# Cross-attention with a two-expert feed-forward on one core: who normalises the attention outputs, and how the second layer norm's variance is formed

## What was changed

The turned outputs of both head groups now go to `a_bank` (segments 0 and 4), ScalarE copies them to `o_raw`, and GpSimd forms the reciprocal by a power of -1 and multiplies. VectorE's reciprocal and product go. The residual's addition also gives the row's sum; GpSimd makes minus the mean of it, ScalarE squares and sums, GpSimd forms the variance and its power; VectorE's two statistics operations go. The rounding of the weight blocks moves from ScalarE to GpSimd. `w_buf1` moves to the second stage's memory, so the 8 early loads into it are gone and the first down chunk is loaded as the second stage begins.

```diff
-        w_buf = [keep("w_buf0", ...), keep("w_buf1", ...)]
+        w_buf = [keep("w_buf0", ...)]
...
-        V_ORDER = [(s, j) for s in range(NQ) for j in range(NCH + (s in (0, 2, 4, 6)))]
-        A_ORDER = [(s, j) for s in range(NQ) for j in range(GH + (s in (1, 3, 5, 6)))]
+        V_ORDER = [(s, j) for s in range(NQ) for j in range(NCH + (s in (2, 4)))]
+        A_ORDER = [(s, j) for s in range(NQ) for j in range(GH + (s in (0, 1, 3, 4, 5, 6)))]
...   SyncE
-                if EARLY <= it < EARLY + 2 * PIECES:
+                if EARLY <= it < EARLY + PIECES:
...
+            for e in range(NE):
+                load_down_chunk(0, e)
             for e in range(NE):
                 load_up_chunk(1, e)
...   GpSimd
             def split_weights(it, w):
+                pool.wait_ge(a_read, a_through(it, 2 * w + 1, MORE))
+                wait(pool, w_stored[w], 16 * it)
+                pool.tensor_copy(w_parts[w][:, HI, :, :], w_raw[w][:, :, :]).then_inc(w_rounded[w], 1)
                 pool.wait_ge(w_rounded[w], it + 1)
...
+            def normalise(it, s, b, g):
+                pool.wait_ge(a_read, a_through(it, s, MORE))
+                pool.tensor_tensor(rsum[:, g, :, :], o_raw[:, g, :, :, DH],
+                                   minus[:, :].unsqueeze(2).to_broadcast([P, NCH, GH]), ALU.pow).then_inc(rsum_done[g], 1)
+                pool.wait_ge(rsum_done[g], b + 1)
+                if g == 0 and b > 0:
+                    pool.wait_ge(v_filled, v_through(b, 2, MORE))
+                pool.tensor_tensor(o_norm[...], o_raw[:, g, :, :, 0:DH], rsum[:, g, :, :]...,
+                    ALU.mult).then_inc(norm_done[g], 1)
...
                 if has(it):
                     values(it, it, 1, r)
+                if has(it - 1):
+                    normalise(it, 0, it - 1, 1)
                 if has(b):
                     power(rstd1[:, :], mv1[:, 1:2], ve1, mv1_done, ve1_done, rstd1_done, b)
...
+                if has(it - 1):
+                    pool.wait_ge(v_read, v_through(it, 2, MORE))
+                    pool.tensor_scalar(row[:, last, M:M + 1], sum2[:, :], -1.0 / M, 0.0, ALU.mult,
+                                       ALU.add).then_inc(mean2_done, 1)
...
-                    power(row[:, last, M + 1:M + 2], row[:, last, M + 1:M + 2], ve2, mv2_done, ve2_done, rstd2_done, it - 1)
...
+                if has(it - 1):
+                    pool.wait_ge(squares_done, it)
+                    pool.tensor_scalar(ve2[:, :], squares[:, :], 1.0 / M, EPS, ALU.mult, ALU.add).then_inc(ve2_done, 1)
+                    pool.wait_ge(ve2_done, it)
+                    pool.tensor_tensor(row[:, last, M + 1:M + 2], ve2[:, :], neghalf[:, :], ALU.pow).then_inc(rstd2_done, 1)
+                if has(it):
+                    normalise(it, 4, it, 0)
...   ScalarE
                     exps(it, s)
+                    if s == 0 and has(it - 1):
+                        take_turned(it, s, it - 1, 1)
+                    if s == 4 and has(it):
+                        take_turned(it, s, it, 0)
...
+                    if s == 4 and has(it - 1):
+                        sc.wait_ge(mean2_done, it)
+                        nc.scalar.activation(squared[:, :], row[:, last, 0:M], ACT.Square, bias=row[:, last, M:M + 1],
+                                             accum_out=squares[:, :]).then_inc(squares_done, 1)
...
-                    if (s == 2 or s == 5) and has(it):
-                        round_weights(it, {2: 1, 5: 3}[s])
...   TensorE
+                if s == 0 or s == 4:
+                    g = 1 if s == 0 else 0
+                    pe.wait_ge(o_moved[g], it + 1 - g)
+                    wait(pe, a_read, before)
+                    transposed(o_sb[:, g, :], bank, a_filled)
...
-                if s == 0:
-                    pe.wait_ge(o_moved[1], it)
-                    transposed(o_sb[:, 1, :], bank, v_filled)
                 if s == 2:
-                    pe.wait_ge(v_read, v_through(it, 0, MORE))
+                    pe.wait_ge(norm_done[0], it)
+                    pe.wait_ge(norm_done[1], it)
...
-                if s == 6:
-                    pe.wait_ge(o_moved[0], it + 1)
-                    transposed(o_sb[:, 0, :], bank, v_filled)
...   VectorE
-            def norm(it, s, b, g):
-                ... reciprocal(rsum, got[..., DH]); tensor_tensor(o_norm, got[..., 0:DH], rsum, mult)
...
-                nc.vector.tensor_tensor(row[:, r, 0:M], v_slot(it, 2, MORE)[0][:, :], x_res[:, :],
-                                        ALU.add).then_inc(v_read, 1)
-            def row_stats(it, b, r): ... bn_stats(stats2, row[:, r, 0:M])
-            def row_moments(b, r): ... bn_aggr(row[:, r, M:M + 2], stats2)
+                nc.vector.scalar_tensor_tensor(out=row[:, r, 0:M], in0=v_slot(it, 2, MORE)[0][:, :], scalar=1.0,
+                                               in1=x_res[:, :], op0=ALU.mult, op1=ALU.add,
+                                               accum_out=sum2[:, :]).then_inc(v_read, 1)
```

More of the change, by code:

```diff
@@ L102, in build_program @@
         single_base = keep("single_base", [1, 1], I32)
-        w_buf = [keep("w_buf0", [P, NE * NCH * 2 * KC * P], F32R), keep("w_buf1", [P, NE * NCH * 2 * KC * P], F32R)]
+        w_buf = [keep("w_buf0", [P, NE * NCH * 2 * KC * P], F32R)]
         inner = ExitStack()
@@ L125, in build_program @@
         o_norm = sb("o_norm", [P, NCH, D], F32)
-        rsum = sb("rsum", [P, NCH, GH], F32)
+        o_raw = sb("o_raw", [P, NG, NCH, GH, DH + 1], F32)
+        rsum = sb("rsum", [P, NG, NCH, GH], F32)
+        minus = sb("minus", [P, 1], F32)
         row = sb("row", [P, RING, ROW], F32)
@@ L134, in build_program @@
         bias1 = sb("bias1", [P, 1], F32)
-        stats2 = sb("stats2", [P, 6], F32)
+        sum2 = sb("sum2", [P, 1], F32)
+        squares = sb("squares", [P, 1], F32)
+        squared = sb("squared", [P, M], F32)
         ve2 = sb("ve2", [P, 1], F32)
@@ L162, in sb2 @@
             return second.enter_context(nc.sbuf_tensor(name, shape, dt))
-        w_buf.append(sb2("w_buf2", [P, NE * NCH * 2 * KC * P], F32R))
+        w_buf += [sb2("w_buf1", [P, NE * NCH * 2 * KC * P], F32R), sb2("w_buf2", [P, NE * NCH * 2 * KC * P], F32R)]
         rows_in = sb2("rows_in", [P, SINGLES + 2 * PER, ROW], F32)
@@ L216, in build_program @@
         o_moved = [sem("o_moved0"), sem("o_moved1")]
+        o_turned = [sem("o_turned0"), sem("o_turned1")]
         rsum_done = [sem("rsum_done0"), sem("rsum_done1")]
-        stats2_done, mv2_done, ve2_done, rstd2_done = (
-            sem(n) for n in ("stats2_done", "mv2_done", "ve2_done", "rstd2_done"))
+        norm_done = [sem("norm_done0"), sem("norm_done1")]
+        mean2_done, squares_done, ve2_done, rstd2_done = (
+            sem(n) for n in ("mean2_done", "squares_done", "ve2_done", "rstd2_done"))
         ldiff_done, one_done, front_done, back_done = (
@@ L278, in v_exists @@
         def v_exists(it, s, j):
-            return has(score_unit(it, s, j)[0]) if j < MORE else has(it + {0: -1, 2: -1, 4: 1, 6: 0}[s])
+            return has(score_unit(it, s, j)[0]) if j < MORE else has(it + {2: -1, 4: 1}[s])
         def a_exists(it, s, j):
-            return has(quad(it, s)[0]) if j < MORE else has(it + {1: 0, 3: 0, 5: 3, 6: -1}[s])
+            return has(quad(it, s)[0]) if j < MORE else has(it + {0: -1, 1: 0, 3: 0, 4: 0, 5: 3, 6: -1}[s])
         def filled(order, exists, it, place):
@@ L302, in v_slot @@
             n = V_ORDER.index((s, j))
-            return v_bank[n % len(v_bank)], filled(V_ORDER, v_exists, it, n - len(v_bank) + 1)
+            return v_bank[(it * len(V_ORDER) + n) % len(v_bank)], filled(V_ORDER, v_exists, it, n - len(v_bank) + 1)
         def a_slot(it, s, j):
             n = A_ORDER.index((s, j))
-            return a_bank[n % len(a_bank)], filled(A_ORDER, a_exists, it, n - len(a_bank) + 1)
+            return a_bank[(it * len(A_ORDER) + n) % len(a_bank)], filled(A_ORDER, a_exists, it, n - len(a_bank) + 1)
         def flip_of_quad(n):
@@ L372, in chunk_ready @@
             n = item % 3
-            eng.wait_ge(chunk_loaded[n], 16 * ((PIECES if n < 2 else NE) + item // 3 * NE))
+            eng.wait_ge(chunk_loaded[n], 16 * ((PIECES if n == 0 else NE) + item // 3 * NE))
         def members(q):
@@ L454, in step @@
                     store_weights(it, 1)
-                if EARLY <= it < EARLY + 2 * PIECES:
+                if EARLY <= it < EARLY + PIECES:
                     n = it - EARLY
[L458 to L465, removed]
+                    sp.wait_ge(w_stored[0], 16 * it)
+                    e, k = n // NCH, n % NCH
+                    sp.dma_start(up_chunk(w_buf[0])[:, e, k, :, :, :].rearrange("p w k n -> p (w k n)").bitcast(F32),
+                                 up_t[e, k]).then_inc(chunk_loaded[0], 16)
             def load_up_chunk(c, e):
@@ L565, in _ @@
             pool.memset(neghalf[:, :], -0.5).then_inc(const_ready, 1)
+            pool.memset(minus[:, :], -1.0).then_inc(const_ready, 1)
```

(53 more changed lines are left out.)

## The program it belongs to

```
# x, ctx: (32, 128, 512) float32; 8 heads of 16 rows; w_fc (2, 2048, 512), w_proj (2, 512, 2048)
q = layernorm(x).reshape(b * 8, 16, 512)        # rows of x are the channels, 512 positions
k = v = ctx.reshape(b * 8, 16, 512)
sm = softmax(einsum('bdm,bdn->bmn', q, k) / 4)  # 512 x 512 for each of 256 heads
x = x + einsum('bmn,bcn->bcm', sm, v).reshape(b, 128, 512)
f = layernorm(x); p = softmax(f @ w_router.T); e = argmax(p)      # two experts
h = f @ w_fc[e].T; a = square(where(h >= 0, h, 0.5 * h))
x = x + p[e] * (a @ w_proj[e].T)
```

## Where the time went without the edit

| | before |
|---|---|
| median of 3 runs | 1670.69 us |
| profiled execution, its own time | 1670.23 us |
| its span | 1668.5 us |
| busy in the span: TensorE / VectorE / ScalarE / GpSimd | 93% / 61% / 58% / 25% |
| busy in 400 to 500 us (first stage): the same four | 92.8 / 93.8 / 85.6 / 44.3 us of 100 |
| first stage | until about 870 us |
| second stage: 910 to 980 us | TensorE busy throughout |
| DMA moved in 880 to 890 us | 389 GB/s |

### One profiled run, no edit

How to read it: one execution, slowest core, us unless ns; L and a number is a source line. 1 busy time by engine, 2 the same in 40 slices (tenths; PEclk the granted TensorE clock), 3 DMA queues, 4 the chain that set the end, 5 groups by cost and what they waited for, 6 DMA issues and landing times. The chain is left out here.

```text
span 1668.5 us, 25126 instructions
## 1 busy us (share of the span) xinstructions
PE 1546.0 (93%) x8340; PEld 934.3 (56%) x8340; DVE 1019.2 (61%) x1885; ACT 960.1 (58%) x1815; POOL 409.0 (25%) x751
## 2 busy tenths in 40 slices
PE   4999999999999999999967999999999999999997
PEld 2433333333333333333326877888888888888885
DVE  6899999999999999999823233333332323333322
ACT  1688888888888888888752233333333333333332
POOL 4244444444444444445230001010000101010100
PEclk9999999999999999999998999999999999999999
DMA  4445545456565565564326757676676676666640
GB/s 146 136 136 186 166 162 181 154 180 199 161 213 181 171 211 174 193 209 155 118 82 233 292 203 278 206 213 211 181 236 188 205 213 207 209 212 182 212 139 26
DMA packets 156942, 306.92 MB, mean 184 GB/s; under 512 B 12240, under 2 KB 49104, under 8 KB 156048
## 3 DMA queue, kind: packets, MB, share of 16 engines
q1 hardware_dynamic: 151536, 288.21, 54.0%
q0 software_dynamic: 5280, 17.11, 2.6%
HBM read 202.18 MB, written 50.92 MB: 152 GB/s over the span
## 5 line engine op out<-in xcount | busy, mean ns | idle before, releaser
L1085 DVE TENSOR_REDUCE maxes<-v_bank 128x1 f32<-128x512 f32 x1024 | 646.9, 679 | 55.3 <-PE v_bank L847 52.9
L687 ACT ACTIVATE probs<-a_bank 128x512 f32<-128x512 f32 x1024 | 549.7, 611 | 124.3 <-PE a_bank L860 123.0
L847 PE MATMUL v_bank<-kst,qst 64*128 64x512 f32 x1024 | 406.7, 478 | 17.6 <-DMA qst<-pad_row 14.1
L860 PE MATMUL a_bank<-qst,kst 64*128 64x512 f32 x1024 | 397.4, 464 | 9.6 <-ACT probs L687 9.3
L860 PEld LDWEIGHTS a_bank<-qst,kst 64*128 64x128 f32 x1024 | 169.8, 185 | 311.5 <-ACT probs L687 236.8
L874 PE MATMUL o_bank<-probs,vt 128*32 128x512 f32 x2048 | 273.6, 605 | 51.3 <-ACT o_sb L754 50.8
L782 ACT ACTIVATE half_h<-v_bank 128x512 f32<-128x512 f32 x132 | 78.9, 598 | 382.1 <-PE v_bank L1002 334.2
L1244 DVE TENSOR_TENSOR leaky<-v_bank,half_h 128x512 f32<-128x512 f32 x132 | 91.3, 692 | 337.2 <-ACT half_h L782 337.1
L1018 PE MATMUL a_bank<-w_buf,act_t 128*128 128x512 f32 x864 | 223.6, 397 | 0.0
L667 POOL DMA_INDIRECT out<-rows_in x33 | 34.7, 1051 | 751.2 <-DVE rows_in L1268 746.1
L1002 PE MATMUL v_bank<-f_even,w_buf 128*128 128x512 f32 x768 | 189.4, 396 | 0.0
(11 more groups left out here) (117 smaller groups left out, 1481.2 us busy)
## 6 DMA issues: line engine op xcount, KB each, us to landing
w_buf<-up_t SPq DMA_DIRECT2D x120, 512.0 KB, 4.3
w_buf<-down_t SPq DMA_DIRECT2D x120, 512.0 KB, 4.4
kst<-kparts SPq DMA_DIRECT2D x96, 256.0 KB, 5.0
qst<-qparts SPq DMA_DIRECT2D x96, 256.0 KB
up_t<-w_parts SPq DMA_DIRECT2D x32, 512.0 KB, 2.9
down_t<-w_parts SPq DMA_DIRECT2D x32, 512.0 KB, 4.5
w_buf<-up_t SPq DMA_DIRECT2D x6, 2048.0 KB, 11.5
w_buf<-down_t SPq DMA_DIRECT2D x6, 2048.0 KB, 10.4
```

The lines of the kernel that those rows point to most:

```text
L687: nc.scalar.activation(probs[:, q % 4, j, :], a_slot(it, s, j)[0][:, :], ACT.Exp, scale=SCALE).then_inc(a_read, 1)
L847: nc.tensor.matmul(bank[:, :], qst[top:top + HALF, slot, hp, c * P:(c + 1) * P], kst[top:top + HALF, slot, hp, :], start=True, stop=True). ...
L860: nc.tensor.matmul(bank[:, :], kst[top:top + HALF, slot, hp, c * P:(c + 1) * P], qst[top:top + HALF, slot, hp, :], start=True, stop=True). ...
L1085: nc.vector.reduce_max(maxes[:, score_slot(r, s), n:n + 1], v_slot(it, s, j)[0][:, :], AX.X).then_inc(v_read, 1)
```

## Timing with the edit

New time over old: 1.0518, so slower.

| | before | after |
|---|---|---|
| median | 1670.41 us (4 runs) | 1755.65 us (4 runs, 1753.75 to 1759.91) |
| ratio | | 1.0518, 95% interval 1.0498 to 1.0538 |
| span of the profiled execution | 1668.5 us | 1754.8 us |
| second stage's first load of rows issued at | 878.06 us | 964.11 us |
| from there to the end | 790.4 us | 790.7 us |

The change costs 85 us (1755.65 - 1670.41), and the first stage loses all of them: the second begins 86.05 us later and takes as long as before.

A forecast was written before the change was run, and what follows sets the result against it. It took a first-stage loop of TensorE and ScalarE as the bound. 0.5 + 0.5 - 0.5, say 0.3 to 0.5 us over 33 iterations, gave 10 to 16 us more: 1680 us, range 1640 to 1730.

The forecast's parts named there:

- a loop of TensorE and ScalarE holds the pace: First stage, 25.4 us an iteration: products wait for the last exponential, next shifted scores for the product, ScalarE for them.
- credited 0.5 us an iteration for VectorE: First stage: VectorE loses about 2.2 us of work an iteration, mostly becoming more waiting; 0.5 us of it counted as gain.
- a bias 1 us late: GpSimd's normalisation ahead of the first layer norm's power: if 16 columns take about 2 us, ScalarE's scale arrives 1 us late.
- the halving: Of the scale's lateness of about 1 us at ScalarE, only half was charged: 0.5 us an iteration.
- its own first step: First stage: the pace is held by a loop of TensorE and ScalarE, with VectorE nearly full; no size of its own.
- The other case it named: GpSimd in the first stage: a power of 16 times 0.35 us would fill it, giving 1750 us or more; no separate chance.
- 0.5 us for ScalarE's copy and square at segment 4: ScalarE gains copy and square together ahead of the next exponentials, about 0.65 us each; 0.5 us of the loop charged.
- the second stage to take as long as before: Second stage should not move: loading 8 MB at 389 GB/s takes 21 us, within the time until the second chunk's use.

## Afterwards

### Why the prediction missed: a late bias, taken for half its price

The main cause of the 85 us is one wait. GpSimd's power of -1 over 16 columns takes 2.92 us and stands, with its product of 0.62 us, ahead of the small operations that give the first layer norm's bias; ScalarE, in its fixed order, sits 1.8 us an iteration until the bias comes, and TensorE behind it. The wait brings a second cost: in about every fourth iteration TensorE's clock falls behind it, about 11 us in all. With the bias formed ahead of the normalisation, and nothing else changed, the kernel took 1690.76 us instead of 1755.65. With a product of 0.22 us in the power's place it took 1686.49 us (one run). And the old kernel with nothing but such a power, unused, at that place took 1736.79 us instead of 1670.

- The prediction said that a loop of TensorE and ScalarE holds the pace and not VectorE, although VectorE was 94% busy. Right: VectorE lost 2.2 us an iteration, and its maxima wait longer instead (75.0 us in 400, against 21.5). It still credited 0.5 us an iteration for VectorE; no run shows it: with the late bias cured the iteration is 25.88 us against 25.45.
- It saw that the normalisation now stands ahead of the bias that ScalarE needs, and supposed 2 us for the power, a bias 1 us late, and charged half of that, 0.5 us. **This is the step that failed, by its size.** The power takes 2.92 us, the bias comes 1.8 us after ScalarE asks, and all of it counts: the time between the products of segments 2 and 3, where ScalarE waits, grows by 1.94 us. In the old kernel with the unused power added a wait of 1.85 us lengthened it by 1.98 us. The prediction gave no row for the halving, and its own first step has ScalarE in the loop that holds the pace. The other case it named, 16 times the 0.35 us that a power costs above a plain operation and a full GpSimd at 1750 us or more, has a time close to the measured one but not its mechanism: GpSimd was 66 to 71% busy, and still waited for others itself.
- It did not think of the clock. After the 1.67 us of idle TensorE the granted clock fell in about every fourth iteration to 0.51, the 1.2 GHz level, and such an iteration took 1.4 us more, about 11 us in all. The Trainium skill, TensorE: Matmul & The Clock Gate, section "What's actually happening", ties the granted clock to how busy the engine has lately been; the rows agree so far: where TensorE did not have this wait, in the old kernel and in the one with the other order, the granted clock was 1.00 from 100 to 860 us. Why most such waits left it there is open.
- It charged 0.5 us for ScalarE's copy and square at segment 4. The number is near by luck (0.35 us at segment 4 to 5, 0.19 us at 0 to 1), the reason is wrong. It also took each for 0.65 us; a copy takes 0.40 us, the square with its read of the sum 0.94 us. With the square taken away the iteration stayed at 27.82 us. With two one-column items added to the old kernel's ring of three banks it took 1690.18 us: the item's place in the ring makes the next segment's second score wait for the last exponential. This covers about what remains of the change once the bias is early (1690.76 us), but not item by item: with the early bias the iteration is 25.88 us against 26.02 with the two items, the drain 19.5 us against 14.9, and the second stage 788.0 us against 791.1. What moving the weights' rounding to GpSimd is worth by itself, and why the second stage is shorter there, is open.
- It expected the second stage to take as long as before. Right: 790.4 us before and 790.7 us after.
- For the engine's choice: the Trainium skill, GPSIMD Engine Reference, section "Engine selection", sends elementwise work to VectorE, with GpSimd about twice as slow for operations with two inputs. For the product the trace shows 0.62 against 0.42 us, for the reciprocal 2.92 us by a power against 0.25 us: the second ratio is what counted here.

In sum, the prediction had the wait on its list and at the right place, gave it 0.5 us an iteration, 16 us in all, where it cost 1.94 us an iteration and, with the clock that fell behind it, 65 us in all, and so closed its range at 1730 us.

### What to carry to other kernels

Work moved to an engine with much idle time still costs whole when it lands ahead of something small that the limiting loop needs: look for the nearest consumer of what stands behind the new work, and take the time from its request to its delivery, undivided. An operation whose cost per column isn't in the trace belongs behind whatever is urgent; here the order of two calls on GpSimd was worth 65 us. And count the places of a ring of banks, not only the work of its items: an item of one column, added to a ring of three, cost 0.20 us at one place and 0.36 us at the other.

### What the runs showed of the hardware that was not expected

- GpSimd's power on 128x16 f32 takes 2.92 us, on 128x1 0.58 us (2.34 us for 15 more columns, 0.16 us each); a product of 128x16 there takes 0.22 us.
- In the changed kernel, where TensorE waits 1.67 us once an iteration of 28 us, the granted clock fell to 0.51 for some 3 us behind this wait in about every fourth iteration, though the engine was busy 85% of the 100 us around. With the wait removed it was 1.00 from 60 to 881 us.
